# Expert rows combined on VectorE, and the second weight matrix applied before the neighbour mean, in a two-layer graph kernel

## The chip, the cores and the metric

One core of one Trainium2 chip runs the whole kernel. The metric is the device time of one execution in microseconds (us).

## What is computed

Everything is float32: x is 3125 nodes by 256 features, with 50000 edges (src, dst). The reference adds four stages to x one after the other, each fed with a layer norm of x:

```python
x = x + gat(ln(x))        # two graph attention layers
x = x + ffn0(ln(x))       # shared expert + top 2 of 8 experts (F = 1024, gelu)
x = x + sage(ln(x))       # n @ W1.T + b1 + mean @ W2.T + b2
x = x + ffn1(ln(x))       # top 2 of 16 experts (F = 512, relu), then a layer norm
# sage: dst, nbr = edge_index
agg = segment_sum(n[nbr], dst); cnt = segment_sum(1, dst)
mean = agg / maximum(cnt, 1)
# ffn: out[t] = sum over the two chosen experts of weight * expert(n[t])
# ffn1: y = n + moe; (y - mean(y)) / sqrt(var(y) + eps) * gamma + beta
```

## The kernel before

The engine programs are written out by hand, each in its own order, and tied by semaphores: SyncE (SP) issues most loads and stores, GpSimd (POOL) the indirect ones. Rows of nodes go in 25 tiles of 128 (NT = 25); edges are sorted into 415 items of 128 edges (NI), each within one node tile, in groups of four (G). `x` stays in SBUF.

**First expert stage.** `experts_vector(v, 0)` makes the token rows, the shared expert's rows and the routing; (token, expert) pairs are sorted into expert tiles. For each tile `experts_gpsimd` (L1623) gathers token rows (L1638), PE turns them (`turn_tensor`, L1901) and multiplies (L1798, L1915), DVE copies the tile's first weights (L2119), the turned rows (L2122) and adds the bias (L2135), and GpSimd scatters the result to `pair_rows` in DRAM (L1645). Before the first gather GpSimd waits for all 25 shared additions (`x_shared`, L1631).

**Picking up the expert rows** (L1735, L1667, L2261). SyncE loads for each node tile its two expert rows, 256 KB, into one of six slots (`pairs_sync`, L1620), waiting for the slot's last use. ScalarE scales both (L1745), GpSimd adds them (L1670), DVE adds the sum to x (L2269) and takes its statistics (L2273, L2276). This goes in six groups of node tiles, `GROUPS` = 0-5, 6-11, 12-16, 17-20, 21-23, 24. Behind each group ScalarE takes the root (L1750), DVE the reciprocal (L2284).

**The mean stage** (L2161 to L2365). The normalised rows (`ln_row`, L446) go through four slots `n_rows` to a DRAM table, `norm_table` (L2175). When it is written GpSimd gathers a source row for every edge (L2194, 415 gathers of 128 rows, ring of 16), PE sums them by a one-hot product (L2252) and DVE adds each item's sum into `sums` (L2347), whose last columns count the edges. Beside this, one step every two groups, PE turns each node tile's own normalised row (L2211) and multiplies it by W1 (L2219), and DVE adds that and the biases to x. After the last item DVE scales the 25 sums to means (L2358), PE turns them and multiplies by W2 with ScalarE's copies (L2204) between, and DVE adds to x (L2364):

```python
which = j // NT                       # product_tensor: 0 own rows, 1 means
for i in range(NT + 2):               # mean_tensor, after the gather loop
    if 1 <= i <= NT:
        turn_mean_tensor(p, NT + i - 1, means[:, (i - 1) % 4, :])
    if i >= 2:
        product_tensor(p, NT + i - 2)
```

**Second expert stage.** `ln_stats` (L431 to L438) takes the statistics of all 25 tiles, ScalarE one root (L443), then DVE makes the 25 token rows through four slots: each waits until PE has turned (L1818) and the DMA has written the row four before it. PE multiplies by the router (L1826); DVE copies the scores (L1942) and routes. SyncE loads half of the second weights (L1597, eight of 512 KB) ahead of the token writes, when the last neighbour sum is done. The expert tiles run as in the first stage.

**The end** (`last_sync`, `last_vector`). For each node tile SyncE loads y (L2401, 20 slots) and the expert rows (six slots), and in the same loop, 18 tiles behind, writes the output (L2407). The expert rows are combined as above; DVE applies mean and deviation (L2419), GpSimd multiplies by gamma (L2387), DVE adds to x (L2425).

Of the kernel before, what the change touches and what calls it, by code (L numbers as in the profile page):

```python
# [96 lines left out]
def build(nc, dr, out):  # L97
# [19 lines left out]
    PICKS, OUTS, BEHIND, YS, NR = 6, 4, 7, 20, 4  # L117
# [40 lines left out]
    rstd = sbuf("ln_rstd", [P, NT])  # L158
    item_tile_row = sbuf("item_tile_row", [1, NI], I32)
# [266 lines left out]
    LN_LAST = LN_GRAPH + 1  # L426
# [541 lines left out]
    def nodes_vector(v, n, rows):  # L968
# [19 lines left out]
        for j in nodes:  # L988
            v.wait_ge(x_ready, j + 1)
            vo(v.bn_stats(stats[:, j, :], x[:, j, :]))  # L990
        vo.wait()
# [3 lines left out]
        part = slice(nodes[0], last + 1)  # L995
        v.tensor_scalar(rstd[:, part], mean_var[:, part, 1], EPS, None, ALU.add).then_inc(var_ready, 1)

    def token_rows_vector(v, n):

        nodes = NODES[n]  # L1000
        part = slice(nodes[0], nodes[-1] + 1)
        v.wait_ge(root_ready, LN_FIRST + n + 1)
        vo(v.reciprocal(rstd[:, part], rstd[:, part]))
        vo.wait()
        for j in nodes:
            if j >= 4:
                v.wait_ge(token_turned, 2 * (j - 3))
                v.wait_ge(token_landed[j % 4], 16 * slot_count(0, j - 4, 4))
            ln_row(v, spaces[0].tok[:, j % 4, :], j).then_inc(token_row, 1)
            yield  # L1010
        if n == 0:
            for c in range(2):
                shared_turn_vector(v, c)
                yield
# [339 lines left out]
    def expert_space(layer, base, w1):  # L1354
# [83 lines left out]
        m.picked = arena.take(PICKS, 2, D)  # L1438
        m.y = arena.take(YS, D)
# [12 lines left out]
    means = arena.take(4, D)  # L1452
# [54 lines left out]
    picked_landed, picked_landed_from = local_landed + x_landed, local_counts + [16, 16, 32]  # L1507
    pair_scaled = sem("expert_rows_scaled")
    pair_summed = sem("expert_rows_summed")
# [11 lines left out]
    def wait_picked(engine, layer, j):  # L1521
        s = j % PICKS
        engine.wait_ge(picked_landed[s], picked_landed_from[s] + 16 * slot_count(layer, j, PICKS))
# [87 lines left out]
    def pairs_sync(q, layer, j):  # L1611
# [5 lines left out]
        if j >= PICKS:  # L1617
            q.wait_ge(pair_added, layer * NT + j - PICKS + 1)
        rows = pair_rows[layer][1:SPARE_ROWS, :].rearrange("(k t p) d -> t p k d", k=2, p=P)
        q.dma_start(m.picked[0:n, j % PICKS, :, :], rows[j, 0:n, :, :]).then_inc(picked_landed[j % PICKS], 16)  # L1620


    def experts_gpsimd(g, layer):  # L1623
# [33 lines left out]
        for n, nodes in enumerate(GROUPS):  # L1657
            for j in nodes:
                pairs_gpsimd(g, layer, j)
            if layer == 1 and n:  # L1660
                for j in GROUPS[n - 1]:
                    gamma_gpsimd(g, j)
        if layer == 1:
            for j in GROUPS[-1]:
                gamma_gpsimd(g, j)

    def pairs_gpsimd(g, layer, j):  # L1667
        rows = spaces[layer].picked[:, j % PICKS, :, :]
        g.wait_ge(pair_scaled, layer * NT + j + 1)
        g.tensor_tensor(rows[:, 0, :], rows[:, 0, :], rows[:, 1, :], ALU.add).then_inc(pair_summed, 1)  # L1670
# [64 lines left out]
    def pairs_scalar(a, layer):  # L1735
# [3 lines left out]
        done = 0  # L1739
        for j in range(NT + 1):  # L1740
            if j < NT:
                wait_picked(a, layer, j)
                rows = m.picked[:, j % PICKS, :, :]
                for k in range(2):
                    o = a.activation(rows[:, k, :], rows[:, k, :], ACT.Copy, scale=m.pair_w[:, k, j:j + 1])  # L1745
                o.then_inc(pair_scaled, 1)
            while done < NGR and (j > GROUPS[done][-1] or j == NT):
                part = rstd[:, GROUPS[done][0]:GROUPS[done][-1] + 1]
                a.wait_ge(var_ready, first + done + 1)
                a.activation(part, part, ACT.Sqrt).then_inc(root_ready, 1)  # L1750
                done += 1
# [168 lines left out]
    def experts_vector(v, layer):  # L1920
        m = spaces[layer]
        n_exp = EX[layer]
        if layer == 0:
            rows = iter(())
            for n in range(NNG):
                nodes_vector(v, n, rows)
                rows = token_rows_vector(v, n)
# [5 lines left out]
        else:  # L1933
            ln_stats(v, LN_GRAPH, lambda j: v.wait_ge(x_graph, x_graph_value[j]))
            v.wait_ge(x_graph, 3 * NT)
            for i in range(NT):
                if i >= 4:
                    v.wait_ge(token_turned, 2 * (NT + i - 3))
                    v.wait_ge(token_landed[i % 4], 16 * slot_count(1, i - 4, 4))
                ln_row(v, m.tok[:, i % 4, :], i).then_inc(token_row, 1)  # L1940
# [198 lines left out]
    mean_w_landed = sem("mean_weights_landed")  # L2139
    b12_ready = sem("mean_bias_ready")  # L2140
# [8 lines left out]
    mean_row = sem("mean_row_ready")  # L2149
# [6 lines left out]
    x_graph_value = {j: 2 * NT + j + 1 for j in range(NT)}  # L2156

# [3 lines left out]
    def mean_sync(q):  # L2161
        q.wait_ge(second_psum, qi(0, NTILES[0] - 1))
        sorted_back_sync(q)
        for n, name in ((0, "L1_gnn_W1"), (1, "L1_gnn_W2")):
            q.dma_start(wa[:, n, :, :], dr[name].rearrange("(o p) i -> p o i", p=P)).then_inc(mean_w_landed, 16)
        for n, name in ((0, "L1_gnn_b1"), (1, "L1_gnn_b2")):
            q.dma_start(b12[:, n, :], dr[name].partition_broadcast(P)).then_inc(mean_w_landed, 16)
        for i in range(NT + 2 * PICKS):
            if i < NT:
                pairs_sync(q, 0, i)  # L2170
            if i >= 2 * PICKS:
                j = i - 2 * PICKS
                n = rows_of(j)
                q.wait_ge(norm_row, j + 1)
# [333 lines left out]
```

## Time and profile before

| | us |
|---|---|
| median of 3 runs | 2977.61 (2972.95 to 2982.35) |
| the profiled execution | 2975.39 |
| its span, first to last instruction | 2974.1 |
| busy in the span: PE, POOL, DVE, ACT | 2128.1, 2006.1, 1742.6, 1108.1 |
| granted TensorE clock, mean | 0.83 of full |

PE is TensorE, DVE is VectorE, ACT is ScalarE, POOL is GpSimd. Times of instructions are in us from the start of the span, or in ns where marked. A granted clock of 1.00 is 2.4 GHz, 0.50 is 1.2 GHz. "SPq" rows are DMA issues of SyncE. In the chain of waits each piece starts where the one before it released it.

### The profile page before, as it was taken

The page shows a single profiled execution, that of the slowest core. Times are in us where ns is not written, and L with a number is a line of the kernel's source. Part 1 is how long each engine was busy: PE and PEld are TensorE (multiplying, and loading weights), DVE is VectorE, ACT ScalarE, POOL GpSimd, SP SyncE. Part 2 cuts the span into 40 slices and gives each one's busy share as a digit, 9 for nine tenths or more (in the row PEclk, how much of TensorE's full clock was granted, in tenths as well). Part 3 has the DMA queues.
Part 4 walks back from the last instruction along what each step waited for, and adds up shares of the span by engine and source line. Part 5 has one row for each costly group of instructions (what it writes and reads, how often), then busy time and mean ns, then how long its engine had stood idle before and what let it go on. Part 6 is the DMA issues. An engine that isn't in the chain of part 4 may idle for free.

```text
span 2974.1 us, 39670 instructions
## 1 busy us (share of the span) xinstructions
PE 2128.1 (72%) x10562; PEld 1702.2 (57%) x10562; DVE 1742.6 (59%) x4161; ACT 1108.1 (37%) x2947; POOL 2006.1 (67%) x1998
## 2 busy tenths in 40 slices
PE   4367768775777777778999999806555555749990
PEld 3245545554555555567889999804343333739980
DVE  7678988884777778883422222255554444564337
ACT  1486556653566666633233333220000000213333
POOL 2777767775777777777767777447777777027655
PEclk9588877777777777878999999958998877769995
DMA  5455455533555555324211111166333334312225
GB/s 135 123 134 131 127 127 134 135 96 96 131 135 135 133 135 136 90 61 142 85 56 39 38 37 39 55 209 201 103 103 103 103 103 97 101 54 72 71 64 171
DMA packets 211595, 315.02 MB, mean 106 GB/s; under 512 B 65825, under 2 KB 157044, under 8 KB 211092
## 3 DMA queue, kind: packets, MB, share of 16 engines
q0 software_dynamic: 84048, 198.89, 24.8%
q1 hardware_dynamic: 126342, 113.20, 12.8%
q8 instruction: 94, 1.54, 0.2%
q14 instruction: 121, 0.99, 0.1%
q10 hardware_dynamic: 990, 0.41, 0.1%
HBM read 276.44 MB, written 36.29 MB: 105 GB/s over the span
## 4 chain that ended last, share of the span: by engine, by line
PE 34%; POOL 10%; DVE 5%; issue 4%; DMA 4%; ACT 1%; SPq 0%; DVEq 0%; POOLq 0%
PE bank L1798 11%; PE bank L1915 10%; POOL arena L2194 10%; PE bank L1866 3%; PE bank L1879 3%; PE bank L2252 3%; DMA arena<-norm_table,arena 2%; PE bank L1826 1%; PE bank L1901 1%; PE bank L2219 1%; DMA arena<-pair_rows 1%; PE bank L1818 1%; DVE x_nodes L2425 0%; DVE ln_stats L2273 0%; DMA norm_table<-arena 0%
## 5 line engine op out<-in xcount | busy, mean ns | idle before, releaser
L685 POOL DMA_INDIRECT arena<-table,arena x830 | 806.4, 972 | 332.8 <-issue 233.4
L823 PE MATMUL bank<-arena 128*128 128x264 f32 x1660 | 609.1, 514 | 188.2 <-DVE arena L1062 122.2
L823 PEld LDWEIGHTS bank<-arena 128*128 128x128 f32 x1660 | 382.3, 249 | 299.9 <-DVE arena L1037 87.6
L1341 POOL DMA_INDIRECT sorted_places<-edge_value,edge_place x391 | 418.9, 1071 | 119.2 <-issue 119.2
L2194 POOL DMA_INDIRECT arena<-norm_table,arena x415 | 405.5, 977 | 138.1 <-issue 118.2
L2252 PE MATMUL bank<-arena 128*128 128x258 f32 x830 | 270.1, 481 | 184.9 <-DMA arena<-norm_table,arena 179.6
L1721 ACT ACTIVATE arena<-bank,arena 128x128 f32<-128x128 f32 x704 | 201.3, 369 | 380.1 <-PE bank L1798 380.1
L1798 PE MATMUL bank<-arena 128*128 128x128 f32 x2816 | 337.4, 276 | 0.2 <-DVE arena L2122 0.2
L2252 PEld LDWEIGHTS bank<-arena 128*128 128x128 f32 x830 | 186.6, 235 | 261.6 <-DMA arena<-norm_table,arena 221.2
L2347 DVE TENSOR_TENSOR arena<-arena,bank 128x258 f32 x415 | 175.9, 424 | 273.4 <-PE bank L2252 242.4
L1062 DVE TENSOR_TENSOR arena<-arena,bank 128x264 f32 x830 | 313.5, 423 | 31.6 <-PE bank L823 27.6
L1798 PEld LDWEIGHTS bank<-arena 128*128 128x128 f32 x2816 | 327.4, 193 | 0.7 <-issue 0.6
L1915 PE MATMUL bank<-arena 128*128 x1408 | 323.7, 379 | 0.1
L1638 POOL DMA_INDIRECT arena<-token_rows,arena x120 | 149.2, 1244 | 216.7 <-DVE arena L2076 124.4
L1915 PEld LDWEIGHTS bank<-arena 128*128 128x128 f32 x1408 | 258.3, 190 | 30.6 <-issue 0.5
L727 ACT ACTIVATE arena<-iota_free,arena 128x128 f32<-128x128 f32 x830 | 262.1, 387 | 0.0
L1037 DVE TENSOR_TENSOR arena<-arena,bank 128x1024 f32<-128x1024 f32 x208 | 252.0, 1212 | 0.7 <-ACT bank L741 0.7
L2204 ACT ACTIVATE arena<-bank 128x256 f32<-128x256 f32 x50 | 19.2, 385 | 560.2 <-PE bank L2211 560.2
L2135 DVE TENSOR_TENSOR arena<-bank,arena 128x256 f32<-128x256 f32 x92 | 39.1, 425 | 287.1 <-PE bank L1915 287.1
L714 ACT ACTIVATE arena<-arena 128x512 bf16<-128x512 bf16 x208 | 146.6, 705 | 42.5 <-DMA arena<-local_rows 42.5
L741 ACT ACTIVATE bank<-arena 128x128 f32<-128x128 f32 (+1 forms) x52 | 14.6, 281 | 372.2 <-DVE arena L1138 372.2
L837 PEld LDWEIGHTS bank<-arena 128*128 128x128 bf16 x830 | 72.5, 108 | 132.6 <-issue 108.2
(320 smaller groups left out, 3114.2 us busy)
## 6 DMA issues: line engine op xcount, KB each, us to landing
arena<-local_rows SPq DMA_DIRECT2D x206, 128.0 KB
arena<-in_L_ffn_w SPq DMA_DIRECT2D x32, 512.0 KB, 10.2
arena<-table,arena POOLq DMA_INDIRECT x830
arena<-pair_rows SPq DMA_DIRECT2D x48, 256.0 KB, 4.4
arena<-in_L_ffn_W1p SPq DMA_DIRECT2D x8, 1024.0 KB, 12.1
arena<-in_L_ffn_W2p SPq DMA_DIRECT2D x8, 1024.0 KB, 12.4
arena<-norm_table,arena POOLq DMA_INDIRECT x415
table<-arena SPq DMA_DIRECT2D x48, 132.0 KB, 2.0
```

Of the source, the lines that this page charges most:

```text
L685: g_.indirect_dma_start(out=ring[:, c % (RING * G), :], out_offset=None, in_=tables[layer], in_offset=bass.IndirectOffsetOnAxis(ap=item_sr ...
L727: ao(a.activation(sum_hot[:, at + k, :], iota, ACT.Square, bias=item_local[:, i:i + 1], scale=-1.0))
L823: p.matmul(bank[SUM_BANKS[i % 4]][:, 0:ROW], sum_hot[:, (g % 3) * G + k, :], ring[:, i % (RING * G), :], start=True, stop=True).then_inc(s ...
L1037: v.tensor_tensor(rows[:, :, 0:HD], rows[:, :, 0:HD], spread(bank[W_BANK][:, w_at:w_at + n * H], 2, HD), ALU.mult).then_inc(msg_ready, 1)
L1062: v.tensor_tensor(into[:, at], into[:, at], bank[SUM_BANKS[i % 4]][:, 0:ROW], ALU.add).then_inc(acc_done, 1)
L1341: g.indirect_dma_start(out=sorted_places, out_offset=bass.IndirectOffsetOnAxis(ap=edge_at[0:n, c:c + 1], axis=0), in_=edge_value[0:n, c:c ...
L1721: a.activation(m.hid[:, s, f, :], bank[2 + s * 2 + f // 4][:, f % 4 * P:(f % 4 + 1) * P], ACTS[layer], bias=m.bcol[:, s, f:f + 1]).then_in ...
L1798: o = p.matmul(bank[hb][:, (f - f0) * P:(f - f0 + 1) * P], m.w1_now[:, s, k, f * P:(f + 1) * P], m.tin_T[:, s, k, :], start=(k == 0), stop ...
L1915: o = p.matmul(bank[6 + s][:, 0:D], m.hid[:, s, f, :], m.w2_flat[:, bass.ds(r * (m.FC * D) + f * D, D)], start=(f == 0), stop=(f == m.FC - 1))
L2194: g_.indirect_dma_start(out=g_ring[:, (g % 4) * G + k, 0:D], out_offset=None, in_=norm_table, in_offset=bass.IndirectOffsetOnAxis(ap=s_dst ...
L2252: p.matmul(bank[4 + i % 4][:, 0:D + 2], g_hot[:, half + k, :], g_ring[:, s0 + k, :], start=True, stop=True).then_inc(n_sums_psum, 1)
L2347: v.tensor_tensor(sums_flat[:, at], sums_flat[:, at], bank[4 + i % 4][:, 0:D + 2], ALU.add).then_inc(n_sums_done, 1)
```

## The change

1. The expert rows of all 25 node tiles get a place of their own and are loaded at once (`picked[:, j]`; two tiles share a semaphore). VectorE scales and adds them in two scalar_tensor_tensor instructions, in both layers; ScalarE's scaling and GpSimd's addition go.
2. Each normalised row is multiplied by W2 before it is written to the table, so that the neighbour sums are sums of products; after the gathers VectorE adds sum / count straight to x.
3. The statistics and token rows of the second expert stage go in four groups (`NODES` = 0-3, 4-9, 10-16, 17-24), the token rows of one group beside the sums of the next.
4. At the end all y rows have their own place, ScalarE applies mean and deviation (with a new `shift` = -mean * rstd), and the output is written behind all loads.
5. GpSimd's first token gather waits for the last shared transpose instead of the last shared addition. The bias loads of the mean stage stand behind the expert rows, and their addition behind the table rows.

```diff
-    LN_LAST = LN_GRAPH + 1
+    LN_LAST = LN_GRAPH + NNG
...
-            g.wait_ge(x_shared, NT)
+            g.wait_ge(shared_turned, 2 * NT)
...
-        if j >= PICKS:
-            q.wait_ge(pair_added, layer * NT + j - PICKS + 1)
...
-        q.dma_start(m.picked[0:n, j % PICKS, :, :], rows[j, 0:n, :, :]).then_inc(picked_landed[j % PICKS], 16)
+        q.dma_start(m.picked[0:n, j, :, :], rows[j, 0:n, :, :]).then_inc(picked_landed[j // 2], 16)
...
     def group_stats(v, layer, n, row):
...
-                v.wait_ge(pair_summed, layer * NT + j + 1)
-                v.tensor_tensor(row(j), row(j), m.picked[:, j % PICKS, 0, :], ALU.add).then_inc(pair_added, 1)
+                wait_picked(v, layer, j)
+                half[j] = vo(v.scalar_tensor_tensor(row(j), m.picked[:, j, 0, :], m.pair_w[:, 0, j:j + 1], row(j),
+                                                    ALU.mult, ALU.add))
+            i = j - 1
+            if nodes[0] <= i <= nodes[-1]:
+                vo.wait(half[i])
+                v.scalar_tensor_tensor(row(i), m.picked[:, i, 1, :], m.pair_w[:, 1, i:i + 1], row(i), ALU.mult,
+                                       ALU.add).then_inc(pair_added, 1)
...
     def mean_sync(q):
...
+        for j in range(NT):
+            pairs_sync(q, 0, j)
         for n, name in ((0, "L1_gnn_b1"), (1, "L1_gnn_b2")):
-            q.dma_start(b12[:, n, :], dr[name].partition_broadcast(P)).then_inc(mean_w_landed, 16)
+            q.dma_start(b12[:, n, :], dr[name].partition_broadcast(P)).then_inc(mean_b_landed, 16)
+        for j in range(NT):
+            n = rows_of(j)
+            q.wait_ge(table_kept, j + 1)
+            q.dma_start(norm_table[j * P:j * P + n, :], t_rows[0:n, j % 4, :]).then_inc(norm_landed[j % 4], 16)
...
+    def table_scalar(a, nodes):
+
+        for j in range(nodes[0], nodes[-1] + 2):
+            if j <= nodes[-1]:
+                mean_turned_scalar(a, j)
+            if j > nodes[0]:
+                i = j - 1
+                a.wait_ge(own_psum, i + 1)
+                if i >= 4:
+                    wait_table_written(a, i - 4)
+                a.activation(t_rows[:, i % 4, :], bank[2 + i % 2][:, 0:D], ACT.Copy).then_inc(table_kept, 1)
+            yield
...
     def product_tensor(p, j):
-        which = j // NT
+        which = 1 if j < NT else 0
...
     def mean_tensor(p):
...
+        for j in range(NT + 1):
+            if j < NT:
+                p.wait_ge(norm_row, j + 1)
+                turn_mean_tensor(p, j, n_rows[:, j % 4, :])
+            if j:
+                product_tensor(p, j - 1)
...
-        for i in range(NT + 2):
-            if i < NT:
...
-                v.tensor_scalar(means[:, i % 4, :], sums[:, i, 0:D], r_cnt[:, i:i + 1], None,
-                                ALU.mult).then_inc(mean_row, 1)
...
+    def mean_nodes_vector(v, n, rows):
+
+        nodes = NODES[n]
+        for j in nodes:
+            v.wait_ge(x_graph, 2 * j + 2)
+            v.scalar_tensor_tensor(x[:, j, :], sums[:, j, 0:D], r_cnt[:, j:j + 1], x[:, j, :], ALU.mult,
+                                   ALU.add).then_inc(x_graph, 1)
+            if j > nodes[0]:
+                v.wait_ge(x_graph, x_graph_value[j - 1])
+                vo(v.bn_stats(stats[:, j - 1, :], x[:, j - 1, :]))
+                next(rows, None)
+                next(rows, None)
...
+        group_variances(v, nodes)
...
     def experts_scalar(a, layer):
...
-            ln_root(a, LN_GRAPH)
-            tokens_scalar(a, 1, range(NT))
+            for n, nodes in enumerate(NODES):
+                part = rstd[:, nodes[0]:nodes[-1] + 1]
+                a.wait_ge(var_ready, LN_GRAPH + n + 1)
+                a.activation(part, part, ACT.Sqrt).then_inc(root_ready, 1)
+                tokens_scalar(a, 1, nodes)
...
+    def last_scalar(a, n):
+
+        a.wait_ge(shift_ready, shift_ready_from + n + 1)
+        for j in GROUPS[n]:
+            y = spaces[1].y[:, j, :]
+            a.activation(y, y, ACT.Identity, bias=shift[:, j:j + 1], scale=rstd[:, j:j + 1]).then_inc(scaled_in, 1)
...
     def last_sync(q):
...
+        for j in range(NT + Y_AHEAD):
             if j < NT:
                 n = rows_of(j)
...
+                q.dma_start(m.y[0:n, j, :], token_rows[1][j * P:j * P + n, :]).then_inc(picked_landed[j // 2], 16)
+            if j >= Y_AHEAD:
+                pairs_sync(q, 1, j - Y_AHEAD)
+        for j in range(NT):
+            n = rows_of(j)
+            q.wait_ge(y_free, j + 1)
+            q.dma_start(out[j * P:j * P + n, :], x[0:n, j, :]).then_inc(out_landed, 16)
```

`Y_AHEAD` is 8. The own rows are turned and multiplied by W1 beside the gathers as before.

## Rows read from the trace of the kernel before

**Rows 1.** Table by stage: us of the stretch, busy (count) of each engine, granted clock, DMA.

```profile
1922.00:1990.00 68.00, 2.35 (x11) 1.75 (x10) 41.72 (x125) 23.88 (x57) 25.99 (x28) 0.52 0.52 164
1990.00:2532.00 542.00, 304.54 (x980) 213.15 (x979) 264.70 (x591) 9.64 (x25) 405.54 (x415) 0.85 0.42 124
...
2575.00:2605.00 30.00, 29.80 (x150) 29.37 (x150) 9.76 (x25) 10.56 (x26) 0.00 (x0) 0.50 0.31 108
...
2896.00:2974.10 78.10, 0.00 (x0) 0.00 (x0) 55.05 (x138) 24.09 (x57) 39.90 (x51) 0.53 0.52 168
```

**Rows 2.** The page's costliest groups, GpSimd's gathers: busy us, mean ns, idle before.

```profile
L2194 POOL DMA_INDIRECT arena<-norm_table,arena x415 | 405.5, 977 | 138.1 <-issue 118.2
...
L1638 POOL DMA_INDIRECT arena<-token_rows,arena x120 | 149.2, 1244 | 216.7 <-DVE arena L2076 124.4
```

**Rows 3.** Chain of waits, 1480 to 1530: start us, us, what.

```profile
1494.04 0.22 PE bank L1892 x2
...
1508.69 0.44 DVE x_nodes L2096
```

**Rows 4.** Timeline, 1496 to 1518: start us, us, engine and instruction, idle before it.

```profile
1509.92 1.64 POOL L1638 DMA_INDIRECT arena<-token_rows,arena  x1 [16.34 <-DVE x_nodes L2096]
...
1515.09 3.19 PE L1798 MATMUL bank<-arena 128*128 128x128 f32 x14
```

**Rows 5.** Timeline, 1920 to 1992, from the experts to the first neighbour gather.

```profile
1927.94 14.97 SPq L1620 DMA_DIRECT2D arena<-pair_rows  x13
...
1930.68 1.71 ACT L1745 ACTIVATE arena<-arena 128x256 f32<-128x256 f32 x4 [14.18 <-DMA arena<-pair_rows]
...
1990.20 0.99 POOL L2194 DMA_INDIRECT arena<-norm_table,arena  x1 [11.96 <-DMA norm_table<-arena]
```

**Rows 6.** Chain of waits, 1905 to 2062 and 2500 to 2670.

```profile
1984.34 4.92 DMA norm_table<-arena
...
2536.00 0.43 PE bank L2211 x2
2536.43 1.71 PE bank L2219 x4
...
2540.78 0.22 PE bank L2211 x2
2540.99 0.87 PE bank L2219 x4
...
2563.86 8.19 DVE ln_stats L431 x25
...
2574.68 0.42 DVE arena L446
...
2605.23 0.58 DVE arena L1942
```

**Rows 7.** DVE by line and shape: busy us, mean ns, idle before.

```profile
L982 DVE SCALAR_TENSOR_TENSOR x_nodes<-arena,x_nodes 128x256 f32<-128x256 f32 x25 | 10.1, 418 | 0.0
```

**Rows 8.** DMA, 2530 to 2625: GB/s in 40 slices of 2.4 us; one issue row.

```profile
GB/s 0 116 370 352 348 347 235 8 0 0 0 0 0 10 0 0 0 0 0 172 214 114 110 110 110 110 110 110 110 62 23 0 0 0 0 0 0 0 0 0
...
arena<-in_L_ffn_w SPq DMA_DIRECT2D x8, 512.0 KB, 7.4
```

**Rows 9.** DVE's last additions, groups by line, 2895 to 2975.

```profile
L2425 DVE TENSOR_TENSOR x_nodes<-x_nodes,arena 128x256 f32<-128x256 f32 x25 | 16.7, 730 | 0.0
```

**Rows 10.** Timeline of the end, 2895 to 2945 and 2960 to 2975.

```profile
2905.86 0.91 ACT L1745 ACTIVATE arena<-arena 128x256 f32<-128x256 f32 x2 [0.99 <-DMA arena<-pair_rows]
...
2909.20 0.91 ACT L1745 ACTIVATE arena<-arena 128x256 f32<-128x256 f32 x2 [0.18 <-DMA arena<-pair_rows]
...
2932.38 4.61 POOL L2387 TENSOR_TENSOR arena<-arena,gamma_beta 128x256 f32<-128x256 f32 x6 [2.91 <-DVE arena L2419]
...
2935.47 4.20 DVE L2425 TENSOR_TENSOR x_nodes<-x_nodes,arena 128x256 f32<-128x256 f32 x6
...
2967.59 1.95 DVE L2425 TENSOR_TENSOR x_nodes<-x_nodes,arena 128x256 f32<-128x256 f32 x4
```

More of the change, by code:

```diff
@@ L994, in nodes_vector, with token_rows_vector @@
         vo.wait()
-        part = slice(nodes[0], last + 1)
+        part = slice(nodes[0], nodes[-1] + 1)
         v.tensor_scalar(rstd[:, part], mean_var[:, part, 1], EPS, None, ALU.add).then_inc(var_ready, 1)
-    def token_rows_vector(v, n):
+    def token_rows_vector(v, layer, n):
         nodes = NODES[n]
         part = slice(nodes[0], nodes[-1] + 1)
-        v.wait_ge(root_ready, LN_FIRST + n + 1)
+        v.wait_ge(root_ready, (LN_FIRST, LN_GRAPH)[layer] + n + 1)
         vo(v.reciprocal(rstd[:, part], rstd[:, part]))
@@ L1437, in expert_space @@
         arena.used = base if layer == 0 else w2_next_at
-        m.picked = arena.take(PICKS, 2, D)
-        m.y = arena.take(YS, D)
+        m.picked = arena.take(NT, 2, D)
+        if layer == 1:
+            arena.used = 0
+            m.y = arena.take(NT, D)
+            assert arena.used <= base
         return m
@@ L1451, in build @@
     n_T = arena.take(2, K * P)
-    means = arena.take(4, D)
+    t_rows = arena.take(4, D)
     r_cnt = arena.take(NT)
@@ L1521, in wait_picked @@
     def wait_picked(engine, layer, j):
-        s = j % PICKS
-        engine.wait_ge(picked_landed[s], picked_landed_from[s] + 16 * slot_count(layer, j, PICKS))
+        s = j // 2
+        engine.wait_ge(picked_landed[s], picked_landed_from[s] + 16 * len(PAIRS[s]) * (1 if layer == 0 else 3))
     def wait_tile_out(engine, layer, q):
@@ L1738, in pairs_scalar @@
         first = LN_PICKS if layer == 0 else LN_LAST
[L1739 to L1749, printed above, removed]
-                a.activation(part, part, ACT.Sqrt).then_inc(root_ready, 1)
-                done += 1
+        for n in range(NGR + 2):
+            rows = table_scalar(a, GROUPS[n - 2]) if layer == 0 and n >= 2 else iter(())
+            if 1 <= n <= NGR:
+                part = rstd[:, GROUPS[n - 1][0]:GROUPS[n - 1][-1] + 1]
+                a.wait_ge(var_ready, first + n)
+                a.activation(part, part, ACT.Sqrt).then_inc(root_ready, 1)
+            for _ in rows:
+                pass
+            if layer == 1 and n >= 2:
+                last_scalar(a, n - 2)
+    def last_scalar(a, n):
[3 more added lines that the diff above has]
+            a.activation(y, y, ACT.Identity, bias=shift[:, j:j + 1], scale=rstd[:, j:j + 1]).then_inc(scaled_in, 1)
     def shared_turn_scalar(a, c):
@@ L1926, in experts_vector @@
                 nodes_vector(v, n, rows)
-                rows = token_rows_vector(v, n)
+                rows = token_rows_vector(v, 0, n)
                 if n >= 2:
@@ L1933, in experts_vector @@
         else:
[L1934 to L1940, printed above, removed]
+            rows = iter(())
+            for n in range(NNG):
+                mean_nodes_vector(v, n, rows)
+                rows = token_rows_vector(v, 1, n)
+            for _ in rows:
+                pass
         v.wait_ge(router_psum, (layer + 1) * NT)
@@ L2156, in build, with wait_table_written @@
     x_graph_value = {j: 2 * NT + j + 1 for j in range(NT)}
+    def wait_table_written(engine, j):
+        engine.wait_ge(norm_landed[j % 4], 16 * (j // 4 + 1))
     def n_value(g):
@@ L2309, in mean_vector @@
                 group_stats(v, 0, n, lambda j: x[:, j, :])
+            if n == 1:
+                mean_weights_vector(v)
             if n:
@@ L2413, in last_vector @@
             if n < NGR:
-                group_stats(v, 1, n, lambda j: m.y[:, j % YS, :])
+                group_stats(v, 1, n, lambda j: m.y[:, j, :])
             if 1 <= n <= NGR:
                 group_root(v, 1, n - 1)
-                for j in GROUPS[n - 1]:
-                    y = m.y[:, j % YS, :]
-                    v.tensor_scalar(y, y, mean_var[:, j, 0:1], rstd[:, j:j + 1], ALU.subtract,
-                                    ALU.mult).then_inc(scaled_in, 1)
+                part = slice(GROUPS[n - 1][0], GROUPS[n - 1][-1] + 1)
+                v.scalar_tensor_tensor(shift[:, part], mean_var[:, part, 0], -1.0, rstd[:, part], ALU.mult,
+                                       ALU.mult).then_inc(shift_ready, 1)
             if n >= 2:
```

142 lines of the change are left out of this document (52 added, 90 removed).

## The prediction

> **What bounds the kernel now.** I read the table by stage first, since the shares of the whole span mix stages with different limits. From 1990 to 2532 us GpSimd issues 415 gathers in 405.5 us of busy time [rows 1, 2]; 542 us / 415 is 1.3 us each, so the neighbour sums go at GpSimd's pace and nothing in the change touches one of them. The two expert stages and the routing between are untouched inside too. What the change can move lies in four places: the hand-over into the first expert stage [rows 3, 4]; 1922 to 1990, where DVE is busy for 41.7 of 68 us and GpSimd's first gather waits for the last table write [rows 1, 5]; 2532 to 2605, where the chain runs through PE, then DVE's statistics, then PE again [rows 6]; and 2896 to the end, where no engine is full but DVE leads with 55 of 78 us [rows 1]. The four together are about 225 us. A change of under 0.3% (9 us) could hardly be measured.
>
> **The sum's base.** The profiled execution took 2975.4 us around its span of 2974.1; the median of the runs shown is 2.2 us above it. The terms are taken from 2975.4, and the forecast is raised by 2.2.
>
> **Unit prices.** 25 bn_stats in a row take 8.19 us, so a 256-column DVE instruction of about 0.41 us costs 0.33 to 0.34 us when others stand behind it [rows 6]. A scalar_tensor_tensor of 128x256 takes 418 ns [rows 7], the same class, so 0.34 us too. From the end of those to the first scaled row pass 2574.68 - 2572.05 = 2.6 us, for 25 aggregates, epsilon, root on ScalarE and reciprocal [rows 6]; for a group of six I estimate 0.4 us of aggregates and 0.8 for the rest.
>
> **Part 1, hand-over into the first expert stage.** PE's last shared transpose is at 1494.0, but GpSimd's first token gather starts at 1509.9, after 16.3 us of idle time that ends with the last shared addition; PE's first expert product follows at 1515.1 [rows 3, 4]. The new wait is met at about 1494.3, so the four gathers are in before the shared sum ends at 1509.1 [rows 3]. DVE still has to copy one tile's weights (2048 columns) and its turned rows, for which I estimate 2.2 us with the waits: PE starts near 1511.3. **Gain 4** (bounds 2 and 6). GpSimd's scatter work between the gathers moves earlier with them.
>
> **Part 2, from the experts to the first neighbour gather.** Removed: 50 scalings on ScalarE, 25 additions on GpSimd; per row, DVE's one addition becomes two scalar_tensor_tensor. Added per row: two transposes, a product, two ScalarE copies, all ahead of the table write. SyncE's loads no longer wait for slots: 25 issues at about 0.5 us from 1927.9 [rows 5] are out by 1941, and the two table-bias loads stand behind them. The first expert rows reach ScalarE at 1930.7 now [rows 5]; the new semaphores count pairs of rows, so the first are in at about 1931.4. DVE no longer waits for the bias load and does the destination arithmetic while the rows travel, so I start it at 1931.4. Before the first table row stand 12 rows of (3 x 0.34 = 1.02 us), two groups of aggregates (0.4 each, the roots hidden) and the two 512-column copies of turned weights (estimated at 0.7 each, twice a 256-column instruction): 14.4 us, with some waiting 1947. Then PE: a row costs 0.43 + 1.71 = 2.14 us at the half clock and 0.22 + 0.87 = 1.09 us at the full one [rows 6]. PE is at the half clock on arrival (0.52 granted over 1922 to 1990 [rows 1]); the same product after the gathers came up to full after three rows [rows 6]. 3 x 2.14 + 22 x 1.09 = 30.4 us, to 1977.4; DVE, with 13 rows of 1.02, 25 row normalisations of 0.34 and four group ends, ends about 4 us earlier. Then a copy of 0.4 (10.56/26 [rows 1]), the last write's 4.9 [rows 6] and 0.9 to the gather [rows 5]: 1983.7 against 1990.2 is 6.5; I take **gain 5** because PE has pauses between groups. Bounds: gain 8 if DVE sets the pace, loss 17 if every row costs 2.14 (53.5 us). GpSimd's memset ends before it matters, and ScalarE's two copies a row (0.8 us) fit beside 1.09.
>
> **Part 3, after the gathers.** Removed: 25 mean rows on DVE, 50 transposes and 25 products on PE with their copies; the chain showed statistics starting only at 2563.9, and the scores were copied at 2605.2 [rows 6]. Added: 25 scalar_tensor_tensor straight from the sums into x, in four groups whose token rows start while the next group is summed. DVE begins at about 2533.4, a us after the last sum is added: 50 x 0.34 = 17.0; 17 token rows 5.8; 25 aggregates and four group ends with their waits 6.8; to 2563. One new wait: the token rows share a queue with eight 512 KB weight loads issued as the last sums end, each 7.4 us to landing, and the queue is busy for six slices of 2.4 us, some 14 us [rows 8]; token row 4 needs token row 0 written, so DVE stands still for about 3 us near 2545, with the sums of the next group behind it. That gives 2566. The last eight rows then go at PE's pace, 29.8/25 = 1.19 us a row at a granted clock of 0.50 [rows 1]: 2575.6. Against 2605.2: **gain 29**. Bounds: 24 if every group end costs 1.2 us more, 34 if the queue doesn't hold row 0 and PE catches up sooner.
>
> **Part 4, the end.** Loads: y and expert rows of one node tile arrived every (2909.20 - 2905.86)/3 = 1.11 us [rows 10], so the last is in near 2927, no longer held up by six slots or by output writes (DVE's last additions began at 2967.6 and ended at 2969.5 [rows 10]; the output took the rest). DVE: two scalar_tensor_tensor, bn_stats and the final addition per row, 1.36 us; its scaling goes to ScalarE. By my table of groups the first eleven to sixteen rows are set by arrivals until about 2924; after that stand 25 additions (8.5), 13 rows of 1.02 (13.3), four group ends (3.6). Beside it GpSimd multiplies 25 rows at 4.61/6 = 0.77 us [rows 10]. What these cost DVE shows in six additions in 4.20 us [rows 10]: 0.70 each for a two-input instruction instead of 0.34. While GpSimd is busy a row costs DVE 3 x 0.70 + 0.34 = 2.44 instead of 1.36 us; of 19 us that loses 19 x (1 - 1.36/2.44) = 8.4, with ScalarE's and the arrivals' unevenness 9. 2924 + 25.4 + 9 + a tail of 2 is 2960: **gain 9.5**. Bounds: 3 and 18. The output writes (25 issues of 0.5 us) follow the additions and cost nothing but the last, as now.
>
> The Trainium skill, SBUF — State Buffer, "Who interferes with whom", says that a VectorE instruction with two SBUF inputs and a GpSimd instruction that reads SBUF exclude one another for the whole instruction. The rows agree in direction and not in size: while the six additions ran at 0.70 us GpSimd went on at 0.77 us an instruction [rows 10], so both got more than taking turns would give. By the rule the sum would be the 2939.5 of the second rival below.
>
> **Sum.** 4 + 5 + 29 + 9.5 = 47.5; 2975.4 - 47.5 + 2.2 = 2930.
>
> **Rivals.** *PE stays at the half clock while it prepares the table.* For it: 50 transposes and 100 small products in a row stayed at 0.50 for 30 us [rows 1], and DVE feeds PE in bursts. Against: the wide product rose within three rows [rows 6]. The first gather comes 17 us late instead of 5 early: 2952. Chance 0.10. *DVE and GpSimd take turns in full at the end*: all of GpSimd's 25 x 0.77 = 19 us falls on DVE instead of my 9, part 4 gains nothing, 2939.5. For: the additions' mean of 730 ns against the 418 of an undisturbed two-input instruction [rows 7, 9]; against: GpSimd's pace of 0.77. Chance 0.12. *More than forecast*: all four terms near their good bounds, 2912; chance 0.08. *It does little of what it says*: the group order stands behind the token writes, the table behind PE, and only some 5 us are left, 2972; nothing in the profile makes all of them fail together, chance 0.03. *Slower*: the neighbour gathers get dearer. GpSimd has no reserve there, so any delay is multiplied by 415; a gather from the token rows takes 1244 ns where these take 977 [rows 2]. At that price the stage grows by 111 us and the result is 3041; it decides from 0.14 us a gather. Against it: the same instructions of DVE run beside them as before. Chance 0.03. The forecast's own case has 0.64, and 2917 to 2943 for itself.
>
> **Range and chances.** 2906 to 2953 takes in the half-clock case and the exclusive-port case and leaves out the two at the edges beyond it. Faster 0.94, within 0.3% 0.03, slower 0.03.
>
> **What would show it.** First product of the first expert stage 3 to 5 us after the last shared addition; first neighbour gather at about 58 us, not 68, after the last expert product, with the clock near 1 in the middle of that stretch; 415 gathers still in 530 us; from the last neighbour sum to the scores' copy 43 us instead of 73; after the last expert tile 68 us instead of 78, with DVE's additions at 0.6 to 0.7 us while GpSimd multiplies. It is wrong if the table's rows come out at 2.1 us each, if DVE waits long for the token writes, or if the gathers slow down.

## The result and the profile after

The changed kernel takes 2934.76 us (median of 4, 2932.17 to 2939.16) against 2979.98 us in the same comparison; the ratio is 0.985, 95% interval 0.9822 to 0.9877, so it is 1.2 to 1.8% faster. The forecast was 2930 in 2906 to 2953. The profiled execution took 2932.17 us around a span of 2930.8, 43.3 us less than the span before.

The table by stage of the changed kernel, with the same columns as [rows 1] (us of the stretch; busy us and count of PE, PE's weight loads, DVE, ACT and POOL; granted clock, DMA share, GB/s). The rows are the table stage, the gathers, the stretch to the scores and the end.

```profile
1918.60:1987.20 68.60, 34.16 (x160) 27.03 (x160) 51.61 (x150) 18.00 (x57) 6.51 (x3) 0.74 0.52 164
1987.20:2528.00 540.80, 313.52 (x977) 220.37 (x978) 264.03 (x590) 9.25 (x24) 405.52 (x415) 0.82 0.43 124
2528.00:2573.00 45.00, 31.41 (x153) 29.82 (x151) 32.88 (x116) 11.52 (x30) 0.00 (x0) 0.50 0.50 165
...
2864.00:2930.80 66.80, 0.00 (x0) 0.00 (x0) 53.04 (x143) 14.17 (x31) 21.92 (x25) 0.52 0.60 190
```

The gathers show 405.5 us of GpSimd in both kernels, and the stretch after them is 45 us instead of 73. The table stage, though, has as many us as before. To read this closely in every kernel I cut each span at the same seven events of its timeline: the last shared product, the first expert product, SyncE's issue (`sorted_places`) that follows the last expert product, the first neighbour gather, the last neighbour sum, the copy of the scores, the last expert tile's addition (starts of the instructions, in us).

| stage | before | changed | forecast | moved |
|---|---|---|---|---|
| hand-over into the first experts | 7.3 | 3.4 | -4 | -3.9 |
| first expert tiles | 407.2 | 407.3 | 0 | 0 |
| table stage, to the first gather | 67.9 | 68.6 | -5 | +0.7 |
| neighbour gathers | 542.2 | 541.8 | 0 | -0.4 |
| to the copy of the scores | 72.8 | 42.7 | -29 | -30.1 |
| routing, second expert tiles | 290.8 | 290.6 | 0 | -0.2 |
| the end | 78.1 | 68.5 | -9.5 | -9.6 |

Everything ahead of these events is untouched by the change; it differed by 0.1 us between these two profiles, but by up to 12 us among the experiments (the last shared product starts between 1503.8 and 1515.7 us). So the experiments below are compared by stage, not by their totals; each edit alone was executed once. A stage that an edit doesn't touch repeats within about 1 us (the end: 68.3 to 69.4), the stretch to the scores within 2 (41.9 to 43.9), the gathers within 5 (538.7 to 543.4).

### The profile page after: what moved, and what is told of

It reads as the page before. It is cut to its first block, busy times and chain, and to the rows that moved or that the text cites. A ratio compares the mean times of both kernels' runs of the same rounds, so it can differ in the third digit from the quotient of the medians.

```text
span 2930.8 us, 39550 instructions
## 1 busy us (share of the span) xinstructions
PE 2151.7 (73%) x10561; PEld 1718.4 (59%) x10562; DVE 1744.5 (60%) x4173; ACT 1085.9 (37%) x2900; POOL 1971.1 (67%) x1948
## 4 chain that ended last, share of the span: by engine, by line
PE 34%; POOL 10%; DVE 5%; issue 4%; DMA 3%; ACT 1%; SPq 0%; DVEq 0%; another core or an unknown queue 0%; POOLq 0%; ACTq 0%
PE bank L1800 11%; PE bank L1917 10%; POOL arena L2197 10%; PE bank L1868 3%; PE bank L1881 3%; PE bank L2275 3%; DMA arena<-norm_table,arena 2%; PE bank L1903 1%; PE bank L2240 1%; PE bank L1828 1%; PE bank L1820 1%; DVE ln_stats L2294 0%; DVE x_nodes L2444 0%; DVE arena L2284 0%; DVE arena L2289 0%
## 5 line engine op out<-in xcount | busy, mean ns | idle before, releaser
L824 PE MATMUL bank<-arena 128*128 128x264 f32 x1660 | 619.1, 521 | 179.2 <-DVE arena L1066 114.0
L824 PEld LDWEIGHTS bank<-arena 128*128 128x128 f32 x1660 | 386.8, 252 | 292.9 <-issue 84.1
L2197 POOL DMA_INDIRECT arena<-norm_table,arena x415 | 405.5, 977 | 187.1 <-issue 118.8
L1345 POOL DMA_INDIRECT sorted_places<-edge_value,edge_place x391 | 412.3, 1054 | 119.2 <-issue 119.2
L2275 PE MATMUL bank<-arena 128*128 128x258 f32 x830 | 281.0, 497 | 184.7 <-DMA arena<-norm_table,arena 180.0
L2275 PEld LDWEIGHTS bank<-arena 128*128 128x128 f32 x830 | 194.1, 245 | 261.3 <-DMA arena<-norm_table,arena 221.8
L1800 PEld LDWEIGHTS bank<-arena 128*128 128x128 f32 x2816 | 327.1, 193 | 2.2 <-DVE arena L2120 1.6
L1917 PEld LDWEIGHTS bank<-arena 128*128 128x128 f32 x1408 | 258.3, 190 | 30.7 <-issue 0.4
L715 ACT ACTIVATE arena<-arena 128x512 bf16<-128x512 bf16 x208 | 146.6, 705 | 44.3 <-DMA arena<-local_rows 44.2
L719 ACT ACTIVATE arena<-arena 128x512 bf16<-128x512 bf16 x208 | 130.8, 629 | 19.4 <-PE bank L838 12.8
```

The source lines that it names most:

```text
L824: p.matmul(bank[SUM_BANKS[i % 4]][:, 0:ROW], sum_hot[:, (g % 3) * G + k, :], ring[:, i % (RING * G), :], start=True, stop=True).then_inc(s ...
L1345: g.indirect_dma_start(out=sorted_places, out_offset=bass.IndirectOffsetOnAxis(ap=edge_at[0:n, c:c + 1], axis=0), in_=edge_value[0:n, c:c ...
L1800: o = p.matmul(bank[hb][:, (f - f0) * P:(f - f0 + 1) * P], m.w1_now[:, s, k, f * P:(f + 1) * P], m.tin_T[:, s, k, :], start=(k == 0), stop ...
L1917: o = p.matmul(bank[6 + s][:, 0:D], m.hid[:, s, f, :], m.w2_flat[:, bass.ds(r * (m.FC * D) + f * D, D)], start=(f == 0), stop=(f == m.FC - 1))
L2197: g_.indirect_dma_start(out=g_ring[:, (g % 4) * G + k, 0:D], out_offset=None, in_=norm_table, in_offset=bass.IndirectOffsetOnAxis(ap=s_dst ...
L2275: p.matmul(bank[4 + i % 4][:, 0:D + 2], g_hot[:, half + k, :], g_ring[:, s0 + k, :], start=True, stop=True).then_inc(n_sums_psum, 1)
```

## Experiments

All edits are to the changed kernel.

### The old wait before the first token gather

```diff
-            g.wait_ge(shared_turned, 2 * NT)
+            g.wait_ge(x_shared, NT)
```

> The changed kernel with one part undone: GpSimd's first token gather of the first expert stage waits for the last shared addition again. If the earlier gather is what moved that hand-over, PE's first expert product goes back from 1511.3 to about 1515 us and the last expert product from 1918.6 to about 1922.3, 3.7 us later, with every later stage as long as in the changed kernel. Rival: PE would have waited for the weight copy on VectorE anyway; then under 1 us moves.

The hand-over is 7.2 us instead of 3.4, all other stages the same (68.4, 542.1, 43.1, 290.1, 69.1). The chain of waits shows it; first the changed kernel, then this one:

```profile
1508.79 0.06 DVE x_nodes L2097
...
1510.71 0.43 DVE arena L2123
1511.14 0.14 issue
1511.28 5.43 PE bank L1800 x32
```

```profile
1511.12 0.44 DVE x_nodes L2097
...
1512.35 3.41 DMA arena<-token_rows,arena
1515.76 0.14 issue
1515.89 0.68 PE bank L1903 x2
...
1517.75 2.35 PE bank L1800 x11
```

The gather's landing (3.41 us) stands in the chain only where GpSimd waited for the additions; in the changed kernel VectorE's copies are what is left. One wait, 3.8 us.

### The memset behind VectorE's destination arithmetic

```diff
+            g.wait_ge(sd_ready, 1)
             g.memset(sums, 0.0).then_inc(ring_ones, 1)
```

> GpSimd zeroes the neighbour sums only after VectorE has done the destination arithmetic, instead of right after its last scatter. Theory: the first tensor_scalar of that arithmetic (5.28 us in the changed kernel, 0.37 before) was shut out by the memset and started VectorE's part of the stage late. Then it takes 0.4 us again, the arithmetic ends near 1924.5 instead of 1929, and the first expert rows are taken as they land, near 1927: the first neighbour gather comes 1 to 2 us earlier than the 68.65 us after the last expert product. Rival: the rows land only at 1929 and nothing moves, or the memset now delays the two-input instructions instead and the stage gets 2 to 4 us longer.

What prompted it are these rows of the changed kernel's timeline:

```profile
1920.72 5.49 POOL L1661 MEMSET arena<- 128x6450 f32 x1
1921.22 5.28 DVE L2316 TENSOR_SCALAR arena<-arena 128x415 f32<-128x415 f32 x1 [1.75 <-DMA arena<-sorted_places]
```

and in the experiment

```profile
1924.52 0.38 DVE L2317 TENSOR_SCALAR arena<-arena 128x415 f32<-128x415 f32 x1 [1.59 <-DMA arena<-sorted_places]
...
1927.51 5.47 POOL L1662 MEMSET arena<- 128x6450 f32 x1 [3.35 <-DVE arena L2328]
1930.37 0.88 DVE L2285 SCALAR_TENSOR_TENSOR x_nodes<-arena,x_nodes 128x256 f32<-128x256 f32 x2 [2.93 <-DMA arena<-pair_rows]
...
1933.05 0.48 DVE L2285 SCALAR_TENSOR_TENSOR x_nodes<-arena,x_nodes 128x256 f32<-128x256 f32 x1 [1.40 <-DMA arena<-pair_rows]
```

The blocked instruction takes 0.38 us again instead of 5.28, and VectorE takes the first rows as they land, 8.4 us after the last expert product (1922.0) instead of 10.4. But it then waits 1.40 us more for the third tile's rows. PE's first turn comes 26.8 us after the last expert product instead of 27.3, and the stage is 68.4 us against 68.6, the same within the noise. So the first half of the theory holds, and most of the 2 us is lost again to the landing of the third tile's rows. The memset beside the scalar_tensor_tensor instructions does them no harm: they follow each other at 0.40 us.

### ScalarE's copies through the group borders

```diff
-        for j in range(nodes[0], nodes[-1] + 2):
-            if j <= nodes[-1]:
+        for j in range(nodes[0], nodes[-1] + (2 if nodes[-1] == NT - 1 else 1)):
+            if j < NT:
                 mean_turned_scalar(a, j)
-            if j > nodes[0]:
+            if j > 0:
```

> ScalarE's copies for the table rows run through the group borders: the turned copy of the next group's first row is made ahead of the copy of the last product of a group, as within a group. Theory: PE waited about 0.9 us at each of five borders (turned copy behind root behind last product) while its 25 rows set the end of the stage, and these 4 us are most of what the forecast of that stage missed. Then the stage (last expert product to first neighbour gather) falls from 68.65 to about 65. Rival: VectorE's rows set the end; then it stays within 1 us of 68.65.

The table stage is 65.2 us instead of 68.6. In the changed kernel's timeline one border reads

```profile
1955.93 0.39 ACT L2218 ACTIVATE arena<-bank 128x256 f32<-128x256 f32 x1 [0.70 <-PE bank L2240]
...
1956.21 0.20 ACT L1742 ACTIVATE ln_rstd<-ln_rstd 128x5 f32<-128x5 f32 x1
1956.30 0.65 ACT L2206 ACTIVATE arena<-bank 128x256 f32<-128x256 f32 x2
...
1956.73 1.13 PE L2240 MATMUL bank<-arena 128*128 128x256 f32 x4 [0.62 <-ACT arena L2206]
```

The copy of the last product, the root and the turned copy stand in a line on ScalarE, and PE waits for the end of it: from the turn at 1955.73 to the product at 1956.73 pass 1.00 us, within a group 0.22. With the copies flowing, the same border has no such wait, and products follow at 1.09 us:

```profile
1957.79 1.03 PE L2240 MATMUL bank<-arena 128*128 128x256 f32 x4
1958.05 0.20 ACT L1742 ACTIVATE ln_rstd<-ln_rstd 128x5 f32<-128x5 f32 x1
1958.15 0.38 ACT L2206 ACTIVATE arena<-bank 128x256 f32<-128x256 f32 x1
...
1958.88 1.03 PE L2240 MATMUL bank<-arena 128*128 128x256 f32 x4
```

Five borders, 3.4 us: PE's rows do set the end of this stage. VectorE is close behind them, since PE now waits for one of its rows (0.93 us at 1965.2). The gathers of this run took 538.7 us instead of 541.8, as in another run that doesn't touch this stage (below); I don't count that.

### The weight loads behind the token writes

```diff
-            w2_next_sync(q, range(0, W2_HALF))
         for j in range(NT):
             n = rows_of(j)
             q.wait_ge(token_row, layer * NT + j + 1)
...
+        if layer == 1:
+            w2_next_sync(q, range(0, W2_HALF))
```

> The eight 512 KB weight loads of the second expert stage are issued behind the 25 token writes instead of ahead of them. Theory: VectorE's wait of 2.3 us for the first token write (ending at 2543.7) goes, with the sums behind it; the scores are copied 1 to 3 us earlier than 42.25 us after the last neighbour sum, the rest being PE at half clock, 25 rows of 1.19 us. Rival: PE's own pace hides the wait wholly, and the stage stays at 42 us; or the loads come too late for the first expert products and the expert stage gets longer.

The stretch to the scores is 40.4 us instead of 42.7, and the second expert tiles are as long as before (290.6). The wait is the one that the forecast named; the changed kernel's timeline shows it with 2.3 us:

```profile
2543.74 0.74 DVE L447 TENSOR_SCALAR arena<-x_nodes,ln_mean_var,ln_rstd 128x256 f32<-128x256 f32 x2 [2.30 <-DMA token_rows<-arena]
```

All of it came back, and the other profiles say the same more sharply. Each of the kernels that leave this stretch alone has this wait, of a different length, and the stretch without the wait is always the same:

| | stretch to the scores | this wait | the rest |
|---|---|---|---|
| ScalarE's copies through the group borders | 41.9 | 1.50 | 40.4 |
| the later memset | 42.7 | 2.28 | 40.4 |
| changed kernel | 42.7 | 2.30 | 40.4 |
| the old wait; the old end; the changed kernel again | 43.1 | 2.68, 2.69, 2.69 | 40.4 |
| the end without gamma | 43.9 | 3.55 | 40.4 |
| the weight loads behind; all three edits | 40.4 | none | 40.4 |

So the wait delays everything behind it one for one. In the chain of waits the last eight token rows on PE start 32.2 us after the last neighbour sum in the changed kernel and 30.0 us here, and take 10.4 us in both.

### One group for the statistics again

The sums are still added straight to x, but `ln_stats`, one root and 25 token rows follow as in the kernel before.

```diff
-            for n in range(NNG):
-                mean_nodes_vector(v, n, rows)
-                rows = token_rows_vector(v, 1, n)
-            for _ in rows:
-                pass
+            for j in range(NT):
+                v.scalar_tensor_tensor(x[:, j, :], sums[:, j, 0:D], r_cnt[:, j:j + 1], x[:, j, :], ALU.mult,
+                                       ALU.add).then_inc(x_graph, 1)
+            ln_stats(v, LN_GRAPH, lambda j: v.wait_ge(x_graph, x_graph_value[j]))
...
+                ln_row(v, m.tok[:, i % 4, :], i).then_inc(token_row, 1)
```

> After the gathers the sums are still added straight to x by one scalar_tensor_tensor each, but statistics, root and token rows of the second expert stage are done for all 25 tiles in one group again. It splits the gain of 30.2 us between the order of the products and the grouping. From prices: 25 x 0.39 + 25 x 0.34 + 2.6, then 30.5 for the token rows on PE at half clock, about 52 us from the last neighbour sum to the copy of the scores, against 42.3 with groups and 72.4 before: two thirds of the gain from the products, one third from the groups. Rival: the groups bring nothing beyond the wait they add, and it is 43 to 45 us.

52.4 us. So of the 30.1 us, 20.4 (72.8 to 52.4) are the products taken out of this stretch and 9.7 (52.4 to 42.7) the groups. This run has no wait for the weight loads; against the 40.4 us without that wait the groups bring 12.0, and the wait takes 2.3 of them back. The gathers took 538.7 us here too, with the table stage at 68.7: the 3 us there go with neither edit.

### The end with the old division of labour

ScalarE scales the expert rows again (two activations a row), GpSimd adds the pair, VectorE adds the sum and applies mean and deviation; all loads stay at once, the output behind them.

```diff
+                    g.tensor_tensor(rows[:, 0, :], rows[:, 0, :], rows[:, 1, :], ALU.add).then_inc(pair_summed, 1)
...
+                        o = a.activation(rows[:, k, :], rows[:, k, :], ACT.Copy, scale=m.pair_w[:, k, j:j + 1])
...
-        for j in range(nodes[0], nodes[-1] + 3):
+        if layer == 1:
...
+                    v.wait_ge(pair_summed, j + 1)
+                    v.tensor_tensor(row(j), row(j), m.picked[:, j, 0, :], ALU.add).then_inc(pair_added, 1)
...
+                    v.tensor_scalar(y, y, mean_var[:, j, 0:1], rstd[:, j:j + 1], ALU.subtract,
+                                    ALU.mult).then_inc(scaled_in, 1)
```

> The last stage alone goes back to the old division of labour (ScalarE scales the expert rows, GpSimd adds the pair, VectorE adds, takes statistics and applies mean and deviation), with all rows still loaded at once and the output behind the loads. If the gain of 9.7 us in that stage came from loading at once, it stays within 2 us of 68.5; if it came from taking GpSimd's additions and the hand-overs away, it goes back to about 78. I expect in between, 73: the wait of 7 us for a slot before 2940 in the old kernel goes, but 25 more GpSimd instructions and the scaling on VectorE stay.

The end is 78.0 us, as in the kernel before (78.1), not the 73 that I expected. The groups by line of this run's end:

```profile
L1753 ACT ACTIVATE arena<-arena 128x256 f32<-128x256 f32 x50 | 20.8, 494 | 14.4 <-DMA arena<-pair_rows 14.4
L1669 POOL TENSOR_TENSOR arena<-arena 128x256 f32<-128x256 f32 x25 | 20.2, 822 | 13.5 <-ACT arena L1753 13.2
L2445 POOL TENSOR_TENSOR arena<-arena,gamma_beta 128x256 f32<-128x256 f32 x25 | 19.3, 802 | 18.2 <-DVE arena L2473 18.2
L2479 DVE TENSOR_TENSOR x_nodes<-x_nodes,arena 128x256 f32<-128x256 f32 x25 | 17.7, 771 | 0.0
L2473 DVE TENSOR_SCALAR arena<-arena,ln_mean_var,ln_rstd 128x256 f32<-128x256 f32 x25 | 14.3, 636 | 0.2
L2310 DVE TENSOR_TENSOR arena<-arena 128x256 f32<-128x256 f32 x25 | 14.0, 574 | 15.8 <-POOL arena L1669 15.8
```

VectorE stands idle 15.8 us for GpSimd's sums; its last additions take 771 ns each (730 before [rows 9], 649 in the changed kernel). With this division of labour twenty-five places instead of six bring nothing: the waits for slots that I saw before 2940 were not what bound the stage. No run has the new division with the six slots.

### The end without gamma

GpSimd's multiplications are left out, so the last rows are added without gamma and the output is not the reference's.

```diff
-        if layer == 1:
-            for j in range(NT):
-                gamma_gpsimd(g, j)
...
-                    v.wait_ge(scaled, j + 1)
+                    v.wait_ge(scaled_in, j + 1)
```

> GpSimd's 25 multiplications by gamma are left out of the computation (the rows are added without gamma); all else is the changed kernel. It measures what GpSimd costs VectorE in the last stage, 68.5 us from the last expert product to the end. My forecast's price is 9 us (then about 60); full turn-taking, each GpSimd instruction added whole to VectorE, is 19 to 22 us (then about 48, but the arrival of the rows until about 2895 sets a floor near 55). No cost would leave it at 67, since only the tail's one multiplication goes.

The end is 59.0 us instead of 68.5: the multiplications cost 9.5 us, 0.38 each. GpSimd's and VectorE's groups in the changed kernel's end, then VectorE's without gamma:

```profile
L2411 POOL TENSOR_TENSOR arena<-arena,gamma_beta 128x256 f32<-128x256 f32 x25 | 21.9, 906 | 40.1 <-ACT arena L1753 40.1
L2444 DVE TENSOR_TENSOR x_nodes<-x_nodes,arena 128x256 f32<-128x256 f32 x25 | 14.6, 649 | 0.0
L2284 DVE SCALAR_TENSOR_TENSOR arena<-arena 128x256 f32<-128x256 f32 x25 | 14.5, 596 | 10.1 <-DMA arena<-pair_rows 10.1
L2289 DVE SCALAR_TENSOR_TENSOR arena<-arena 128x256 f32<-128x256 f32 x25 | 14.0, 561 | 0.0
L2294 DVE BATCH_NORM_STATS2 ln_stats<-arena 128x6 f32<-128x256 f32 x25 | 10.0, 414 | 0.0
```

```profile
L2286 DVE SCALAR_TENSOR_TENSOR arena<-arena 128x256 f32<-128x256 f32 x25 | 12.0, 479 | 0.0
L2281 DVE SCALAR_TENSOR_TENSOR arena<-arena 128x256 f32<-128x256 f32 x25 | 11.5, 477 | 11.5 <-DMA arena<-pair_rows 11.5
L2291 DVE BATCH_NORM_STATS2 ln_stats<-arena 128x6 f32<-128x256 f32 x25 | 10.1, 421 | 0.0
L2441 DVE TENSOR_TENSOR x_nodes<-x_nodes,arena 128x256 f32<-128x256 f32 x25 | 8.8, 420 | 0.0
```

The three groups with two tile inputs fall by 2.5, 2.5 and 5.8 us; bn_stats, with one, doesn't move. The 9.5 us contain the hand-over of the tail as well (one multiplication, about 1 us).

### Wider work for PE in the token rows

```diff
+            if layer == 1:
+                for half in range(2):
+                    p.matmul(bank[7][:, half * 256:(half + 1) * 256], ones16, ident.bitcast(BF16),
+                             start=True, stop=True)
```

> In the token rows of the second expert stage PE gets two more bfloat16 matmuls of 256 columns per row, into an unused bank; the results are untouched. In that stretch PE is always busy at a granted clock of 0.50. Theory: the narrow router products (16 columns) and 128-column transposes are too little work for the clock to rise, and the wider ones lift it to 1.0; then a row costs 1.19/2 + 0.25 = 0.85 us, the last eight rows take 3 us less and the stage falls from 42.7 to about 39. Rival: the clock stays at 0.50, a row costs 1.19 + 0.5 us, and with 25 rows the stage grows by 6 to 12 us.

The stretch grows from 42.7 to 50.1 us. The table by stage of this run, 2550 to 2570:

```profile
2550.00:2560.00 10.00, 9.84 (x52) 8.98 (x53) 8.34 (x31) 2.40 (x7) 0.00 (x0) 0.50 0.26 93
2560.00:2570.00 10.00, 9.83 (x52) 9.04 (x51) 3.25 (x9) 2.40 (x7) 0.00 (x0) 0.50 0.26 93
```

PE is busy for 98% and the granted clock stays at 0.50 (1.2 GHz). The rival held: a row costs 1.52 us instead of 1.17. Of the 7.4 us by which the stretch grew, 1.2 are a longer wait for the first token write (3.50 instead of 2.30 us). What would lift the clock here stays open.

### The three small edits together

> The later memset, ScalarE's copies through the group borders and the weight loads behind the token writes, together. The stages of the single runs say: table stage 65.2 instead of 68.6, after the gathers 40.4 instead of 42.7, the later memset nothing or half a us. 5.5 to 6 us faster than the changed kernel, about 2929. If two of them cover the same wait it is 3 us.

> The changed kernel unaltered, as the measure for the combined one on the same chip: 2931 to 2939 us, 0.985 of the kernel before.

In five executions each on one chip, the combined kernel took 2927.0 us (2923.51 to 2934.36), ratio to the kernel before 0.9833, interval 0.9816 to 0.9851; the changed kernel took 2932.44 us (2929.78 to 2942.7), 0.9862, interval 0.984 to 0.9884. By stage the table is 65.3 against 68.7 us and the stretch to the scores 40.4 against 43.1, 6.1 us together, and the medians are 5.4 us apart. The intervals of the ratios overlap, so the gain of the whole rests on the stages. Of the kernels that compute the whole result it has the lowest median.

## Why the prediction was right, and where it wasn't

The total is right: 43.3 us less in the profiled executions where the sum had 47.5, and the difference comes from one stage, the table's.

**Hand-over: right.** Forecast 4, moved 3.9, and undoing the one wait gives 3.8 back.

**Table stage: a gain of 5 was forecast, it got 0.7 us longer.** The failing step is "3 x 2.14 + 22 x 1.09 = 30.4 us". The mechanism was as put: PE sets the end, its first three rows go at the half clock and the rest at the full one. The chain of waits of the changed kernel, VectorE's first rows and PE's first products:

```profile
1930.25 0.40 DVE x_nodes L2284
1930.64 0.40 DVE x_nodes L2289
1931.04 0.34 DVE ln_stats L2294
...
1947.00 2.07 PE bank L2240 x4
...
1949.50 1.71 PE bank L2240 x4
...
1951.63 0.99 PE bank L2240 x4
...
1952.84 0.87 PE bank L2240 x4
```

2.07 and 1.71 us a product, then 0.99 and 0.87. But from PE's first turn to its last product pass 35.3 us (1945.86 to 1981.17), not 30.4. ScalarE's order at the group borders took 3.4 of the 4.9, which the experiment gave back; I had written that its two copies a row "fit beside 1.09", counting busy time and not the order in which they are issued. The other 1.5 us on PE were not taken apart. The rest of the miss lies ahead of PE's start, 27.3 us after the last expert product where I had 24.7. A scalar_tensor_tensor with a column of weights costs 0.39 to 0.40 us in a row of them (the first two rows of the fence), not 0.34, which is 1.2 us over the 24 that stand there. And VectorE began on the rows 10.4 us after the last expert product instead of 9.1. The forecast's "GpSimd's memset ends before it matters" was wrong there: the memset held up the destination arithmetic, and without it VectorE began at 8.4. Yet that was worth only 0.5 us to PE's start, because the third tile's rows landed no earlier. What the new products cost this stage, and what the expert rows' new way gave it, no run separates.

**After the gathers: right, and in the main for the reasons given.** Forecast 29, moved 30.1. The wait near 2545 ended at 2543.7 and is worth 2.3 us (forecast 3); in the last eight rows PE went at 1.17 us a row at the half clock (forecast 1.19). The split into 20.4 for the products and 9.7 for the groups came as expected (52.4 us against 52). The path is not quite the one forecast, though: it had VectorE set the pace up to the last eight rows, and in the changed kernel's chain PE sets it from 2552.25 on, over fifteen rows, with a pause at the last group border:

```profile
2559.47 0.52 PE bank L1820 x2
2560.02 0.39 ACT arena L1730
2560.40 0.11 ACT ln_rstd L1675
2560.53 0.21 DVE ln_rstd L1007
...
2561.24 0.69 PE bank L1820 x2
```

The root stands behind ScalarE's copy here too, and PE is idle for 1.25 us. No run tests what another order would give.

**The end: right in size, wrong in two of its reasons.** Forecast 9.5, moved 9.6; the loss to GpSimd's multiplications was put at 9 and measured as 9.5. But the text also counted on rows "no longer held up by six slots or by output writes", and that part alone brought nothing: with the old division of labour and all loads at once the end is 78.0. The gain needed the new division. Of its parts VectorE's idle time shows, 15.8 us for GpSimd's sums against 10.1 for the rows' landing; what sharing less with GpSimd gave was not measured apart. The forecast also had "the first eleven to sixteen rows" set by their arrival, until 28 us after the last expert tile. In the trace VectorE waits for the third tile's rows until 2874.15, 11.8 us after it, and for no later ones. The sum still came out, by luck: VectorE's own price for such a row, 0.39 + 0.40 + 0.34 = 1.13 us, is almost the 1.11 us that I had taken for its arrival.

**The rivals.** The half clock in the table stage fell: 0.87 us a product from the fourth row on. Full turn-taking at the end fell too, 0.38 us for each GpSimd instruction of 0.9 and not the whole. By the Trainium skill, SBUF — State Buffer, "SBUF: two separate sides", each would have blocked the other for all its length; the measurement here is against that. No gather got dearer (405.5 us of GpSimd in both kernels).

## What to carry to other kernels

Price a stage by the engine that ends last, but for every engine in its loop check the order of its queue at the group borders: three short instructions in a line cost PE 0.7 us each time although ScalarE was busy for only 18 of 68.6 us. An addition that takes two helpers (scale there, add elsewhere) can be dearer than two instructions on the engine that needs the result, when that engine would wait for it. A linear product moved ahead of a memory round trip paid here because it left a stretch where little ran beside it: it put 25 rows of PE ahead of the table and took 20 us out of the stretch behind the sums. And look at what a load shares its queue with: eight weight loads ahead of the token writes cost 1.5 to 3.6 us, a different amount each time, and behind them they cost the expert tiles nothing (290.6 us in both).

## What the hardware showed beyond the forecast

- A one-input tensor_scalar of 128x415 took 5.28 us beside a GpSimd memset and ended 0.3 us behind it; alone it takes 0.38. Scalar_tensor_tensor instructions beside the same memset kept their pace of 0.40 us. That agrees with the Trainium skill, SBUF — State Buffer, "Who interferes with whom", by which VectorE's two-port modes exclude GpSimd while two-input instructions contend only with GpSimd's reads. The trace doesn't name the mode; that tensor_scalar takes 0.38 us and a scalar_tensor_tensor of the same 415 columns 0.59 fits it.
- While GpSimd multiplied, both sides lost. A scalar_tensor_tensor took up to 0.87 us instead of 0.39 (below), and GpSimd's instructions, 0.72 us at their shortest in the kernel before, took 0.87 to 0.90. Two in 0.87 us is still less than the 0.39 + 0.72 of taking turns.

```profile
2889.45 0.86 DVE arena L2284
2890.31 0.87 DVE arena L2289
```

- PE busy for 98% of 20 us, with 256-column bfloat16 products among the work, stayed at a granted clock of 0.50, while the table stage's 256-column float32 products rose to full within three rows.
- The part of the kernel ahead of the change ends at times that differ by 12 us among the twelve profiles. Its cause was not looked for.
